# Two transformer layers with attention on one core: statistics and normalised tiles in halves, and a limit on VectorE's side work in a step

**Profile.** How to read it: one execution, slowest core, us unless ns; L and a number is a source line. 1 busy time by engine, 2 the same in 40 slices (tenths; PEclk the granted TensorE clock), 3 DMA queues, 4 the chain that set the end, 5 groups by cost and what they waited for, 6 DMA issues and landing times.

```text
span 1070.1 us, 16414 instructions
## 1 busy us (share of the span) xinstructions
PE 944.3 (88%) x5256; PEld 414.3 (39%) x5256; DVE 781.6 (73%) x1429; ACT 665.3 (62%) x1290; POOL 260.9 (24%) x348
## 2 busy tenths in 40 slices
PE   7598779998999889998999999999898899988982
PEld 5353323333444344443444434444433333333321
DVE  5497667798667787667776677867787989999722
ACT  1015455676776657666677756666676668768790
POOL 6145422202221423123222233312221200010011
PEclk8888799998999999999999989999999979989996
DMA  5890084312211621003520235000044422111011
GB/s 184 228 236 25 1 264 101 74 30 57 57 27 37 138 59 28 8 25 82 116 44 20 54 69 131 10 24 22 27 115 88 80 53 56 28 47 33 16 39 31
DMA packets 53574, 73.95 MB, mean 69 GB/s; under 512 B 23101, under 2 KB 30655, under 8 KB 52047
## 3 DMA queue, kind: packets, MB, share of 16 engines
q1 hardware_dynamic: 46398, 69.47, 27.0%
q10 hardware_dynamic: 7092, 3.43, 1.2%
HBM read 40.33 MB, written 28.07 MB: 64 GB/s over the span
## 4 chain that ended last, share of the span: by engine, by line
PE 60%; ACT 11%; DVE 9%; issue 7%; SPq 6%; DMA 3%; POOL 2%; ACTq 1%; POOLq 0%; DVEq 0%
PE acc L803 16%; PE single L773 11%; PE single L787 10%; ACT prob L938 8%; PE single L828 6%; PE single L841 6%; PE single L745 4%; SPq L577 4%; DVE mx L1087 4%; PE single L757 3%; PE single L815 2%; ACT gi L962 2%; PE single L735 1%; DMA qs<-max_rows 1%; ACT ge L963 1%
## 5 line engine op out<-in xcount | busy, mean ns | idle before, releaser
L1087 DVE TENSOR_REDUCE mx<-single 128x1 f32<-128x512 f32 x1024 | 646.0, 684 | 205.7 <-PE single L773 196.6
L938 ACT ACTIVATE prob<-single 128x512 f32<-128x512 f32 x1024 | 539.0, 614 | 208.3 <-PE single L787 207.8
L787 PE MATMUL single<-qs,ks 51*128 51x512 f32 x1024 | 252.6, 492 | 35.3 <-DVE mx L1087 23.7
L803 PE MATMUL acc<-prob,va 128*17 128x512 f32 x2048 | 278.1, 616 | 3.1 <-ACT oraw L949 1.8
L773 PE MATMUL single<-ks,qs 49*128 49x512 f32 x1024 | 228.0, 444 | 50.5 <-ACT prob L938 35.5
L787 PEld LDWEIGHTS single<-qs,ks 51*128 51x128 f32 x1024 | 99.5, 190 | 326.8 <-ACT prob L938 126.1
L773 PEld LDWEIGHTS single<-ks,qs 49*128 49x128 f32 x1024 | 102.4, 196 | 118.6 <-ACT prob L938 76.2
L745 PE MATMUL single<-hT,wqkv 128*128 128x512 f32 x128 | 68.0, 666 | 3.3 <-ACT hT L885 3.3
L1318 POOL TENSOR_SCALAR gi<-gi 128x512 f32<-128x512 f32 x32 | 19.8, 618 | 201.1 <-ACT ge L963 201.1
L803 PEld LDWEIGHTS acc<-prob,va 128*17 128x17 f32 x2048 | 34.3, 96 | 84.9 <-issue 56.1
L828 PE MATMUL single<-hT,wfc 128*128 128x256 f32 x256 | 63.8, 392 | 0.0
(11 more groups left out here) (80 smaller groups left out, 562.4 us busy)
## 6 DMA issues: line engine op xcount, KB each, us to landing
q_rows<-parts SPq DMA_DIRECT2D x93, 128.0 KB, 2.4
qs<-q_rows SPq DMA_DIRECT2D x62, 192.0 KB
k_rows<-parts SPq DMA_DIRECT2D x90, 128.0 KB, 2.4
ks<-k_rows SPq DMA_DIRECT2D x30, 384.0 KB
oT<-oraw SPq DMA_DIRECT2D x128, 32.0 KB, 2.0
osum<-sum_rows SPq DMA_DIRECT2D x32, 128.0 KB
xs<-in_x SPq DMA_DIRECT2D x4, 512.0 KB, 8.0
rec<-oraw SPq DMA_DIRECT2D x128, 2.0 KB, 1.7
```

The lines of the kernel that those rows point to most:

```text
L787: mm = pe.matmul(to[t], ks[g][rows, h, s * P:(s + 1) * P], qs[g][rows, h, :], start=True, stop=True)
L803: mm = pe.matmul(acc[h * CW:h * CW + VW, :], va[u % 2][:, s, i % GROUPS * HG + h, :], prob[:, (n - 1) % DEEP, k, :], start=(s == 0), stop= ...
L938: act.activation(prob[:, step % DEEP, h * TILES + t, :], banks(e)[t], ACT.Exp).then_inc(exp_done, 1)
L1087: dve.tensor_reduce(mx[:, item(u, i) % 2, t, h * TQ + qt, kh:kh + 1], banks(e)[t], AX.X, ALU.max).then_inc(mx_out, 1)
```

**Old kernel.**

| kernel before | value |
|---|---|
| median of 3 runs | 1067.98 us (1064.85 to 1069.47) |
| profiled execution: time / span | 1072.13 us / 1070.1 us |
| TensorE matmuls busy | 944.3 us (88%) |
| VectorE busy | 781.6 us (73%) |
| of it the row maxima, 1024 of 684 ns | 646.0 us |
| ScalarE busy | 665.3 us (62%) |
| GpSimd busy | 260.9 us (24%) |
| granted TensorE clock, mean | 0.944 |
| chain of waits, share by engine | PE 60%, ACT 11%, DVE 9%, issue 7%, SP queue 6%, DMA 3% |

**Task.**

```python
# layer 0 (c: condition, mask over keys and queries)
shift_msa, scale_msa, gate_msa, shift_mlp, scale_mlp, gate_mlp = split(silu(c) @ ada_w.T + ada_b, 6)
h = layernorm(x) * (1 + scale_msa) + shift_msa
x = x + gate_msa * attention(h, mask)            # qkv, scores / 4, softmax, @ v, @ proj_w
h = layernorm(x) * (1 + scale_mlp) + shift_mlp
x = x + gate_mlp * (gelu(h @ fc1_w.T + fc1_b) @ fc2_w.T + fc2_b)
# layer 1 (w: the same condition)
gamma, beta = w @ Wg.T + bg, w @ Wb.T + bb
h = gamma * (layernorm(x) * ln_g + ln_b) + beta
h1 = attention(h) / 16 @ Wp.T + bp + x           # softmax first, divided after it
return gamma * (layernorm(h1) * ln_g + ln_b) + beta + h1
```

**Modification.** Statistics and normalised tiles are issued for two of a half's four tiles at a time (`stat` and `xn` with a last index of 0 or 1), with gaps between them. GpSimd's work on the statistics is still one entry for four tiles, after the second half. The two projections of a front get a gap behind each. The statistics of layer 1, which a projection's residual ran right behind itself, become entries of their own. `dense` adds up the estimated VectorE time (`SIDE`, in us) of what it picks in a step, and ends a chain's turn in this step where an entry would carry a sum that isn't zero over 1.45.

```diff
+SIDE = dict(stat=1.2, xn=0.8, fin=0.75, gelu=0.7, proj=1.4, fc2=0.7)
+SIDE_MOST = 1.45
...
+def statistics(u, k, th):
+    return [(0, [("stat", u, k, th, 0)]), GAP, (0, [("stat", u, k, th, 1), ("stats", u, k, th)])]
+
 def norm(u, k, th):
-    return [(0, [("stats", u, k, th)]), GAP, (0, [("xn", u, k, th), ("bias_in", u, k, th)]), GAP,
+    return [*statistics(u, k, th), GAP, (0, [("xn", u, k, th, 0)]), GAP, (0, [("xn", u, k, th, 1), ("bias_in", u, k, th)]), GAP,
             *job("lnT", u, k, th, 0), *job("lnT", u, k, th, 1), GAP]

 def front(u, th):
-    steps = [*job("proj", u, 2 * th), *job("proj", u, 2 * th + 1)]
+    steps = [*job("proj", u, 2 * th), GAP, *job("proj", u, 2 * th + 1), GAP]
     if u < B:
         return steps + norm(u, 1, th)
-    return steps + [GAP, (0, [("stats", u, 1, th)]), GAP, *[(0, [("fin", u, t)]) for t in (4 * th, 4 * th + 1)], GAP,
+    return steps + [*statistics(u, 1, th), GAP, *[(0, [("fin", u, t)]) for t in (4 * th, 4 * th + 1)], GAP,
                     *[(0, [("fin", u, t)]) for t in (4 * th + 2, 4 * th + 3)]]
...
     def dense(now):
-        picked = []
+        picked, side = [], 0.0
...
                 if cost and room[0] < cost / 2 and events[0][-1] == 0:
                     break
+                vector = sum(SIDE.get(e[0], 0) for e in events if not is_job(e) or is_last(e))
+                if side and side + vector > SIDE_MOST:
+                    break
+                side += vector
                 c[3].pop(0)
                 room[0] -= cost
                 picked += events
...
-            def stats(e):
-                _, u, k, th = e
+            def stat_(e):
+                _, u, k, th, half = e
                 b = u % B
-                if k == 1 and u >= B:
-                    return
                 if k == 0 and u < B:
                     dve.wait_ge(x_in[b][th], 16)
-                for t in range(4 * th, 4 * th + 4):
+                tiles = (4 * th + 2 * half, 4 * th + 2 * half + 1)
+                for t in tiles:
                     i = dve.bn_stats(stat[:, t, :], xs[:, b * TT + t, :])
                 link(i)
-                for t in range(4 * th, 4 * th + 4):
+                for t in tiles:
                     i = dve.bn_aggr(mv[:, t, :], stat[:, t, :])
-                i.then_inc(stats_done, 1)
-                dve.wait_ge(stats_done, counts[e])
+                if half == 0:
+                    link(i)
+                else:
+                    i.then_inc(stats_done, 1)
+                    dve.wait_ge(stats_done, counts[("stats", u, k, th)])
...
             def xn_(e):
...
-                for t in range(4):
+                for t in (2 * half, 2 * half + 1):
...
                 else:
                     dve.tensor_tensor(xt, bank_, xt, ALU.add).then_inc(job_dve, 1)
                     dve.wait_ge(job_dve, jobs[e][2])
-                    for t in range(t0, t0 + many):
-                        i = dve.bn_stats(stat[:, t, :], xs[:, (u % B) * TT + t, :])
-                    link(i)
-                    for t in range(t0, t0 + many):
-                        i = dve.bn_aggr(mv[:, t, :], stat[:, t, :])
-                    if half_done:
-                        n = counts[("stats", u, 1, t0 // 4)]
-                        i.then_inc(stats_done, 1)
-                        dve.wait_ge(stats_done, n)
```

More of the change, by code:

```diff
@@ L175, in put_max @@
         return [("mstore", *e[1:]) for e in max_rows(step)] + [("mput", *e[1:]) for e in max_rows(step - 2)]
-    plan += [("warm", 0), ("stats", 0, 0, 0), ("silu",), ("stats", 0, 0, 1), ("xn", 0, 0, 0)]
+    plan += [("warm", 0), ("stat", 0, 0, 0, 0), ("stat", 0, 0, 0, 1), ("stats", 0, 0, 0), ("silu",)]
+    plan += [("stat", 0, 0, 1, 0), ("stat", 0, 0, 1, 1), ("stats", 0, 0, 1), ("xn", 0, 0, 0, 0), ("xn", 0, 0, 0, 1)]
     add("mod", 0)
@@ L181, in schedule @@
         add("lnT", 0, 0, 0, cc)
-    plan.append(("xn", 0, 0, 1))
+    plan += [("xn", 0, 0, 1, 0), ("xn", 0, 0, 1, 1)]
     add("qk", 0, 4)
@@ L732, in lnT @@
                 bank_ = wait_bank(pe, e[:-1])
-                pe.wait_ge(xn_done, 4 * counts[("xn", u, k, th)])
+                pe.wait_ge(xn_done, 2 * counts[("xn", u, k, th, 1)])
                 for t in range(4):
@@ L1024, in mod @@
                     dve.tensor_tensor(l1c[:, 2:4, :], l1c[:, 2:4, :], modc[:, 10:12, :], ALU.add).then_inc(modulation_done, 1)
-            def stats(e):
-                _, u, k, th = e
+            def stat_(e):
+                _, u, k, th, half = e
                 b = u % B
-                if k == 1 and u >= B:
-                    return
                 if k == 0 and u < B:
                     dve.wait_ge(x_in[b][th], 16)
-                for t in range(4 * th, 4 * th + 4):
+                tiles = (4 * th + 2 * half, 4 * th + 2 * half + 1)
+                for t in tiles:
                     i = dve.bn_stats(stat[:, t, :], xs[:, b * TT + t, :])
                 link(i)
-                for t in range(4 * th, 4 * th + 4):
+                for t in tiles:
                     i = dve.bn_aggr(mv[:, t, :], stat[:, t, :])
-                i.then_inc(stats_done, 1)
-                dve.wait_ge(stats_done, counts[e])
-            def xn_(e):
[L1043 to L1052, removed]
-                for t in range(4):
+                if half == 0:
[3 more added lines that the diff above has]
+                    dve.wait_ge(stats_done, counts[("stats", u, k, th)])
+            def xn_(e):
+                _, u, k, th, half = e
+                if half == 0:
+                    dve.wait_ge(rstd_done, counts[("stats", u, k, th)])
+                    if counts[e] > 1:
+                        prev = [p for p in plan[:plan.index(e)] if p[0] == "lnT"][-1][:-1]
+                        dve.wait_ge(job_full, jobs[prev][0] + 1)
+                    if th == 0 and (before := sum(p[0] == "fin" for p in plan[:plan.index(e)])):
+                        for k4 in range(4):
+                            dve.wait_ge(out_stored[k4], 16 * before // 4)
+                for t in (2 * half, 2 * half + 1):
                     tt = 4 * th + t
@@ L1167, in _ @@
             first = dict(silu=silu, mask=mask_)
-            does = dict(mod=mod, stats=stats, xn=xn_, sm=sm, neg=neg, mrow=mrow_, orec=orec, fin=fin, gelu=gelu)
+            does = dict(mod=mod, stat=stat_, xn=xn_, sm=sm, neg=neg, mrow=mrow_, orec=orec, fin=fin, gelu=gelu)
             for e in plan:
@@ L1259, in stats @@
                 if readers and readers[-1][0] == "xn":
-                    pool.wait_ge(xn_done, 4 * counts[readers[-1]])
+                    pool.wait_ge(xn_done, 2 * counts[readers[-1]])
                 elif readers:
@@ L1301, in bias_in @@
                 _, u, k, th = e
-                pool.wait_ge(xn_done, 4 * counts[("xn", u, k, th)])
+                pool.wait_ge(xn_done, 2 * counts[("xn", u, k, th, 1)])
                 if u == 0 and k == 0:
@@ L1333, in _ @@
                     continue
-                if e == ("xn", 0, 0, 1):
+                if e == ("xn", 0, 0, 1, 1):
                     pool.wait_ge(xn_done, 8)
```

**Estimate beforehand.** TensorE was taken to bound the kernel, busy 944 of 1070 us. Regains of 12 us, less some 1 us at the end and 2 us for later dense chains, gave 9 us: 1059 us, range 1048 to 1070 us.

**Effect.** About level: a run takes 0.47% less time than it did.

The changed kernel takes 1063.72 us in the median of 14 runs (1057.91 to 1066.88), the kernel before 1069.34 us beside it (14 runs). The ratio is 0.9953, with a 95% interval of 0.9935 to 0.9971: faster by about 5 us.

The account below looks back on a forecast made before the run.

Parts of the forecast that it names:

- 2 us for later dense chains: Dense chains later in the plan: a loss of 2 us, set against the 12 us regained.
- The strongest way to a slower kernel: Unit boundaries: added gaps delay the next unit's projections, TensorE waits some 5 us at two or three; 1074 us; slower 0.15.
- That 23.7 us is what the change can win: Score matmuls wait 23.7 us for row maxima in 19 places; this, with weight-load and ScalarE losses beside it, is winnable.
- The fronts of layer 0, 1.5 us each for four: Bursts of residuals and statistics on VectorE at four layer-0 fronts: spreading them regains 1.5 us each.
- The first normalisations, half a microsecond each: Bursts at about six first normalisations inside the attention: halving and spreading regains half a microsecond each.
- The layer 1 fronts, 1 us each for three: Three layer-1 fronts regain 1 us each, less because VectorE is busy 45.89 of 50 us there, without slack.
- The end, 1 us: Kernel's end: a loss of some 1 us, as statistics that ran between the last two projections come after both.

**Why the prediction was right in direction and too large.**

The prediction was 1059 us, 9 us below the kernel before; measured were 5.6 us by the medians (1063.72 us beside 1069.34 us, ratio 0.9953). **The main cause of the small gain: the halves and gaps won about 17 us (1.6%) and gave back some 10 to 12 us (1.0 to 1.1%), because the gaps pushed four q and k jobs of the next unit into one step, whose stores then held up SP's queue ahead of two units: TensorE stood still 3.37 us and 6.83 us there.** With only these jobs spread over three steps, and all else as in the change, the kernel took 1050.64 us, ratio 0.984 (0.978 to 0.9901, four runs).

*The step that failed: "2 us for later dense chains".* The term was mis-sized: some 10 to 12 us. It was measured twice. In the changed kernel, spreading the late jobs took the ratio from 0.9953 to 0.984. In the kernel before, holding the same chain back took it to 1.0126, and spreading the jobs there brought it to 1.0028. The second pair has all the old bursts of side work on VectorE, so the halves have no part in this cost. The path: the four jobs had been picked in three steps (99, 101, 102) and came all in step 106 (and 170), because a chain that has come within a step of its due step (107 and 171) gets room for everything it has left. At the second place their 24 stores hold SP's queue for 16 us (781.16 to 797.26 us); the load of the row maxima, in the list behind them, is issued 13.6 us after the store of these maxima; TensorE stands still for 6.83 us, and the clock is at its lower level for 17 us from 802.5 us on. At the first place GpSimd, waiting for the same kind of stores, is late with a normalisation that a projection needs, and TensorE waits 3.37 us. The spread shortened the one wait to 2.2 us and removed the other. In the traces this is where the difference lies: the time without a matmul fell by 8.9 of the 9.2 us between the two spans, while 14 us at the lower clock stayed.

*The strongest way to a slower kernel* was told as TensorE waiting some 5 us for keys at two or three unit boundaries, 1074 us. Place and size were near: there was one wait of 6.83 us ahead of the last unit and one of 3.37 us ahead of the unit before it. Not the keys came last but, once, the row maxima, queued behind stores and keys, and, once, GpSimd's normalisation. It was right in kind, and should have stood in the sum instead of beside it: the chain had a due step of 93 for its MLP part and ended at 96 already in the kernel before, so every added gap went onto a chain that had no slack.

*"That 23.7 us is what the change can win"*, the whole of TensorE's waits for maxima. This failed too. The wait is 26.1 us after the change and 25.2 us with the jobs spread, and yet that kernel is 17 us faster than before. Much of what was won lay in two other places.

One was a wait on another engine: GpSimd's reciprocal roots stood behind 5.5 us of bias additions, the transposes of the second batch element waited 6.71 us for them, and gaps at this place alone, with VectorE's work undivided, gave 1059.53 us, ratio 0.9924 (0.9885 to 0.9964). The prediction gave this whole class half a microsecond for each of six places, and put it down to VectorE. The changed kernel has not even won all of it: a standstill of 4.00 us for the same roots is left, and counts among the 26.1 us as a wait for a maximum.

The other was the clock behind short standstills. In steps 40 to 111 the kernel before has five standstills of 1.9 us behind bursts, and 13.7 us at the lower clock, in three stretches that begin 0.6 to 2.1 us after the end of one. The changed kernel has none over 0.82 us for maxima there, and its clock falls only at the wait of 3.37 us, for 3.4 us; with the jobs spread it does not fall. The three other kernels with the old bursts there have 20.5, 23.9 and 23.9 us at the lower clock, the two others with halves and gaps 3.4 us each. So short standstills behind bursts cost twice, by the wait and by the clock after it, and the change does away with the second cost there. Which of the halves, the gap between the projections or the separate statistics does it was not run apart. Nor is it shown how many of the microseconds between the ratios of 0.9924 and 0.984 it is worth: their intervals overlap.

*The fronts of layer 0, 1.5 us each for four:* their standstills for maxima were 7.7 us in sum and are 4.3 us. At two fronts one standstill of 1.9 us became three of together 2.2 us, at the other two none is left, so 3.4 us came back of 6 us. *The first normalisations, half a microsecond each:* at the four of layer 1 the standstill of 1.93 us became two of together 1.5 us, 0.4 us each, as forecast.

The Trainium skill, TensorE: Matmul & The Clock Gate, Part 1, says that the array's slow clock is its resting state, which activity lifts. The trace agrees in that the clock fell in a standstill and rose again under work: granted 1.00 until 799.5 us, 0.50 in the second half of a standstill of 6.83 us and for 12.6 us of matmuls behind it, 0.95 in the 6 us after these.

*The layer 1 fronts, 1 us each for three:* no gain is seen. Steps 178 to 255 took 213.4 us in the changed kernel, against 211.1 to 212.3 us in three kernels with the old fronts and 217.1 us in the profile of before. That VectorE has no slack there, as the prediction said, holds (47.32 us busy of 50).

*The end, 1 us:* from the start of the last `oT` normalisation to the end were 16.2 us before and 16.7 us after, so half a microsecond.

*The limit on VectorE's side work*, which the prediction did not price: lifted, with halves and gaps kept, 1063.66 us, ratio 0.996 (0.9925 to 0.9995), no different from the change with it.

What stays open: undoing the halves and gaps in the late chain alone, so that the jobs come early again, gave 0.9935 (0.9901 to 0.9969). It lost the bunch and won little, so the six bursts that came back must be worth something: in its trace two of them are standstills of 2.15 us, and the time without a matmul is 120.6 us against 115.5 us with the jobs spread. The intervals are too wide to say how much.

**What to carry to other kernels.**

A gap that smooths one engine is a delay for everything behind it in the same chain: before adding one, look up when the chain ends and what it feeds, and what the scheduler does with a chain that is late (here it emptied the chain into one step). Where a queue is served in the order of the list, a bunch of stores holds up whatever small load stands behind it, so look at the issue times on the queue, not only at the waits of the engines. And look for an engine's cost in all rows that wait beside a burst, the clock after a standstill too, not only in the row with its name: waits of 6.7 us and 4.0 us under the names of VectorE's tiles were GpSimd's.

**What the runs showed of the hardware.**

Issuing was not cheap: 12 stores of 128 KB each took SP's queue 7.54 us, 0.63 us each (7.58 and 7.60 us in two other kernels, and up to 8.58 us for the stores of q). Four transfers of 2 KB took it 2.47 us in the kernel with the jobs spread, no less each, so it is not the bytes that take this time. The Trainium skill, DMA: Bandwidth & Descriptors, section Issuing engines are not separate DMA queues, says that the time to initiate a DMA is usually small relative to the DMA itself. Here 0.63 us of issuing stands beside 2.4 us from the issue to the landing of the median store, and 24 issues in a row kept a load of 8 KB waiting, so in this queue the measurement differs from the page's usual case.

The same program is granted a different share of the clock in each execution, and its time goes with it: of the changed kernel's 14 runs the fastest, 1057.91 us, had 0.964 and the slowest, 1066.88 us, 0.956. That spread of 9 us is more than the change is worth.
